# A graph layer by counted and gathered neighbour sums: 65 of 156 sub-blocks counted instead of 61, offsets read as packed words, each step's count product opened two slots later, and a rearranged prologue

### What does this kernel compute?

```python
# x (6250, 128); src, dst (100000,), dst sorted; edge_attr (100000, 128); W (128, 384); b (128,)
h = jnp.maximum(_layernorm(x, axis=-1), 0.0)
agg_src  = jax.ops.segment_sum(h[src], dst, num_segments=6250)
agg_edge = jax.ops.segment_sum(edge_attr, dst, num_segments=6250)
out = x + jax.nn.relu(jnp.concatenate([h, agg_src, agg_edge], axis=1) @ W.T + b)
```

### What does the change do?

- The steps count 3, 2, 3, 2, ... sub-blocks: 65 counted instead of 61, so 325 count tiles instead of 305 and 91 gathered sub-blocks (455 indirect DMAs) instead of 95 (475). The tables are 140 and 98 columns wide instead of 144 and 106: 13 applies of either width instead of 9 and 17.
- The bases and offsets of a step are packed three to a word by VectorE in the prologue, loaded as up to eight words and unpacked in register arithmetic; the loads are made in the middle of the step before.
- The apply opens in slot 2 instead of slot 0 and ends by slot 25 instead of 28; its addition to the accumulator is issued ahead of the joins of the last sub-block of a step, and the count tiles end by slot 28.
- ScalarE clears the far columns of the table after the fourth copy instead of ahead of the first.
- In the prologue the third bf16 part is made by VectorE instead of GpSimd, the clearing of half the accumulator moves from GpSimd to VectorE's start, the identifiers are copied after chunk 5 instead of after all, and GpSimd reads the flag before it waits for the stored table.

```diff
-COUNTED = tuple(2 + (i % 3 == 0) for i in range(STEPS))
+COUNTED = tuple(3 - i % 2 for i in range(STEPS))
...
-NC = {15: 144, 10: 106}
-SLACK = 22
+NC = {15: 140, 10: 98}
+SLACK = 15
...
-APPLY = [min(NT * PARTS, NT * PARTS * k // (SPS * J - 2)) for k in range(SPS * J + 1)]
+APPLY_FROM, APPLY_TO = 2, (SPS - 1) * J
+COUNTS_TO = SPS * J - 2
+LOAD_AT = 2
+APPLY = [min(max(NT * PARTS * (k - APPLY_FROM) // (APPLY_TO - APPLY_FROM), 0), NT * PARTS) for k in range(SPS * J + 1)]
+COUNTS = [[min(n * k // COUNTS_TO, n) for k in range(SPS * J + 1)] for n in TILES]
...
+        def tile_off(words, c):
+
+            return (words[(c - 1) // 3] >> (8 * ((c - 1) % 3))) & 127
+
+        def sub_base(words, s):
+
+            return words[0] if s == 0 else words[0] + ((words[1 + (s - 1) // 3] >> (8 * ((s - 1) % 3))) & 255)
...
-            for c in range(NCH):
-                tiles = slice(*CHUNKS[c])
-                pool.wait_ge(mid_ready, c + 1)
-                pool.tensor_tensor(parts[:, tiles, 2, :], split(c), parts[:, tiles, 1, :], ALU.subtract
-                                   ).then_inc(parts_ready, 1)
-                if c == 0:
-                    pool.memset(acc[:, 1, :], 0.0).then_inc(acc_zero, 1)
-
             pool.wait_ge(flag_ready, 1)
+            general = pool.value_load(flag[0:1, 0:1], min_val=0, max_val=1)
             pool.wait_ge(h_stored, 16 * (NCH + 1))
-            general = pool.value_load(flag[0:1, 0:1], min_val=0, max_val=1)
...
+                if c == IDS_AFTER:
+                    copy_ids()
             second_part(NCH - 1)
...
                     act.wait_ge(counted, k + 1)
-                    if c == 0:
+                    if c == 0 and i >= 2:
+                        act.wait_ge(applied, i - 1)
+                    if c == CLEARED_AT:
                         act.wait_ge(cleared, i + 1)
...
                 for i in range(STEPS):
-                    clear(i)
-                    offs = offsets(i)
+                    words = words_next
                     for c in range(TILES[i]):
-                        copy_counts(i, c, None if c == 0 else offs[c - 1])
+                        if c == CLEARED_AT:
+                            clear(i)
+                        if c == CLEARED_AT + 2 and i + 1 < STEPS:
+                            words_next = offsets(i + 1)
+                        copy_counts(i, c, words)
...
-            link(dve.memset(outside[:, :], -1.0))
+            dve.memset(outside[:, :], -1.0)
+            link(dve.memset(acc[:, 1, :], 0.0))
...
+            def third_part(c):
+
+                tiles = slice(*CHUNKS[c])
+                dve.wait_ge(mid_ready, c + 1)
+                dve.tensor_tensor(parts[:, tiles, 2, :], split(c), parts[:, tiles, 1, :], ALU.subtract).then_inc(parts_ready, 1)
+            between = {0: (low,), 1: (floats,), 2: (high, falls_in_rows), 3: (far_rows,), 4: (far_steps,), 5: (far_tail,)}
             moments(0)
             for c in range(NCH):
                 if c + 1 < NCH:
                     moments(c + 1)
                 scales(c)
-                if c in between:
-                    between[c]()
+                for f in between.get(c, ()):
+                    f()
+                if c > 1:
+                    third_part(c - 2)
                 if c > 0:
                     residue(c - 1)
...
-                last_base = None
+                def words_of(i):
+
+                    subs = (*bases(packed[0:1, i, 0:1], N - 1, "it is an edge's dst, which names a node"),
+                            *bases(packed[0:1, i, 1:3], 2 ** 24 - 1, "each is made of three numbers below 256"))
+                    return subs, bases(packed[0:1, i, 3:3 + (TILES[i] + 1) // 3], 2 ** 24 - 1,
+                                       "each is made of three numbers below 256")
+                words_next, step_base = words_of(0), {}
                 for i in range(STEPS):
-                    first = bases(sub_base[0:1, i * SPS:(i + 1) * SPS], N - 1, "each is an edge's dst, which names a node")
-                    offs = bases(tile_off[0:1, i, 1:TILES[i]], CB - CW,
-                                 "the general path is taken where a tile's offset is over its limit")
+                    sub_words, tile_words = words_next
+                    step_base[i] = sub_words[0]
                     for p in range(SPS):
                         n = i * SPS + p
-                        for c in range(TILES[i] * p // SPS, TILES[i] * (p + 1) // SPS):
+                        if p == SPS - 1 and i > 0:
+                            add_apply(i - 1, step_base[i - 1], n)
+                        for c in range(COUNTS[i][p * J], COUNTS[i][(p + 1) * J]):
                             if c > 0:
-                                join(i, c, offs[c - 1])
+                                join(i, c, tile_words)
                             if TILE0[i] + c + CHOTS < TILE0[STEPS]:
                                 count_hot(TILE0[i] + c + CHOTS)
-                        if p == SPS - 1 and i > 0:
-                            add_apply(i - 1, last_base, n)
-                        add_sub(n, first[ORDER[COUNTED[i]][p]])
+                        if p == LOAD_AT and i + 1 < STEPS:
+                            words_next = words_of(i + 1)
+                        add_sub(n, nc.s_assert_within(sub_base(sub_words, ORDER[COUNTED[i]][p]), 0, N - 1,
+                                                      skip_runtime_bounds_check_because="it is an edge's dst"))
...
                         for j in range(J):
                             at = p * J + j
-                            for c in range(TILES[i] * at // slots, TILES[i] * (at + 1) // slots):
+                            for c in range(COUNTS[i][at], COUNTS[i][at + 1]):
                                 count(TILE0[i] + c)
                             if i > 0:
-                                if at == 0:
+                                if at == APPLY_FROM:
                                     open_apply(i - 1)
                                 apply(i - 1, APPLY[at], APPLY[at + 1])
```

More of the change, by code:

```diff
@@ L41 @@
 HI_DVE = (3, 4, 6)
+IDS_AFTER = 5
 J = 5
@@ L71 @@
 PARTS = 3
-NC = {15: 144, 10: 106}
-SLACK = 22
+NC = {15: 140, 10: 98}
+SLACK = 15
 CLEAR = {n: v - 2 * SLACK for n, v in NC.items()}
 CB = max(NC.values())
+CLEARED_AT = 4
+assert all((CLEARED_AT + 1) * (CW - 1) < v for v in CLEAR.values())
+NPACK = 8
+SUB_MID, SUB_SLACK = 200, 55
 ESLOTS = 5
@@ L128, in gnn_program @@
         lo_t = sb("lo_t", [P, ROWS * TPR], FP32)
-        sub_base = sb("sub_base", [1, SUBS], I32)
-        tile_off = sb("tile_off", [1, STEPS, CT], I32)
+        packed = sb("packed", [1, STEPS, NPACK], I32)
         next_first = sb("next_first", [ROWS, 1], I32)
         gaps = sb("gaps", [ROWS, TPR], FP32)
-        offs_far = sb("offs_far", [1, STEPS], FP32)
+        offs_far = sb("offs_far", [1, 2, STEPS], FP32)
         ident = sb("ident", [P, P], FP32)
@@ L164, in gnn_program @@
         tile_base = lent[0:1, 4 * ROW:4 * ROW + TPR * ROWS].bitcast(I32)
+        past_splits = gathered[:, :, :, :].rearrange("p k j f -> p (k j f)").bitcast(FP32)[:, SPLITS * CH * F:]
+        offs = past_splits[0:1, 0:TPR * ROWS].rearrange("a (i t) -> a i t", t=SPS * J)
+        part_packed = falls[0:1, 0:STEPS * NPACK].rearrange("a (i k) -> a i k", k=NPACK)
         splits = gathered[:, :, :, :].rearrange("p k j f -> p (k j f)").bitcast(FP32)[:, 0:SPLITS * CH * F].rearrange(
@@ L445, in second_part, with copy_ids @@
                 act.copy(parts[:, slice(*CHUNKS[c]), 1, :], split(c)).then_inc(mid_ready, 1)
+            def copy_ids():
+                act.wait_ge(wt_ps, 1)
+                act.copy(wt[:, :, :], win_ps[:, 0, 0:3 * F].rearrange("p (k f) -> p k f", k=3)).then_inc(wt_ready, 1)
+                for n, arr in enumerate((rel_t, rel_t, code_t, code_t, lo_t, lo_t)):
+                    act.wait_ge(ids_t, n + 1)
+                    o = arr[:, 0:ROWS * TPR].rearrange("p (r c) -> p c r", c=TPR)[:, (n % 2) * J:(n % 2) * J + J, :]
+                    act.copy(o, count_ps[:, n % 4, 0:J * ROWS].rearrange("p (c r) -> p c r", r=ROWS)).then_inc(ids_copied, 1)
             root(0)
@@ L488, in offsets @@
                 def offsets(i):
+                    words = (TILES[i] + 1) // 3
                     return nc.values_load_multi_w_load_instructions(
-                        tile_off[0:1, i, 1:TILES[i]], engines=[act.engine], min_val=0, max_val=CB - CW,
-                        skip_runtime_bounds_check_because="the general path is taken where a tile's offset is over its limit")[1]
+                        packed[0:1, i, 3:3 + words], engines=[act.engine], min_val=0, max_val=2 ** 24 - 1,
+                        skip_runtime_bounds_check_because="each is made of three numbers below 256")[1]
                 def clear(i):
                     n = TILES[i]
-                    if i >= 2:
-                        act.wait_ge(applied, i - 1)
```

(63 more changed lines are left out.)

### What does the profiler show before the change?

How to read it: one execution, slowest core, us unless ns; L and a number is a source line. 1 busy time by engine, 2 the same in 40 slices (tenths; PEclk the granted TensorE clock), 3 DMA queues, 4 the chain that set the end, 5 groups by cost and what they waited for, 6 DMA issues and landing times.

```text
span 727.8 us, 20260 instructions
## 1 busy us (share of the span) xinstructions
PE 599.1 (82%) x7806; PEld 562.4 (77%) x7806; DVE 391.7 (54%) x1421; ACT 303.3 (42%) x420; POOL 499.4 (69%) x501
## 2 busy tenths in 40 slices
PE   1001888998899889988988889888898989888997
PEld 1001778888898889888988888888898889888897
DVE  4996534445446444554564546544744564365327
ACT  3925433344435343444354444435534553345300
POOL 7373777777777777777777777777777777777100
PEclk9999988989999889989999999989999999899999
DMA  9046555655565556555655566555655655555157
GB/s 234 2 138 210 160 150 156 170 151 156 166 173 166 151 151 169 153 151 169 172 159 161 162 179 162 161 154 168 175 154 165 170 168 168 147 167 159 41 148 207
DMA packets 80589, 115.11 MB, mean 158 GB/s; under 512 B 24407, under 2 KB 51199, under 8 KB 80491
## 3 DMA queue, kind: packets, MB, share of 16 engines
q1 hardware_dynamic: 57157, 65.86, 30.7%
q0 software_dynamic: 22864, 46.85, 24.3%
q10 hardware_dynamic: 470, 1.06, 0.6%
HBM read 105.73 MB, written 8.00 MB: 156 GB/s over the span
## 4 chain that ended last, share of the span: by engine, by line
PE 70%; DVE 11%; POOL 5%; DMA 4%; issue 4%; ACT 3%; DVEq 3%; ACTq 0%; POOLq 0%; SPq 0%
PE apply_ps L926 27%; PE win_ps L893 22%; PE count_ps L911 11%; PE win_ps L899 5%; POOL gathered L419 4%; ACT counts L512 3%; DVEq L701 2%; DVE hot_code L696 2%; PE turn_ps L832 2%; DMA h<-x 1%; DVE offs_far L601 1%; DVE stats L544 1%; DMA parts<-x 1%; DVE counts L729 1%; PE count_ps L984 1%
## 5 line engine op out<-in xcount | busy, mean ns | idle before, releaser
L419 POOL DMA_INDIRECT gathered<-h_table,gather_idx x475 | 459.7, 968 | 151.7 <-issue 146.5
L926 PE MATMUL apply_ps<-counts,parts 128*128 128x106 bf16 (+1 forms) x3822 | 329.7, 223 | 50.0 <-DVE acc L722 48.7
L512 ACT CAST counts<-count_ps 128x600 f32 (+1 forms) x305 | 210.3, 690 | 357.9 <-PE count_ps L911 355.5
L926 PEld LDWEIGHTS apply_ps<-counts,parts 128*128 128x128 bf16 x3822 | 272.3, 106 | 78.9 <-issue 50.8
L893 PE MATMUL win_ps<-hot,edge_rows 128*128 128x64 f32 x1560 | 271.1, 289 | 7.6 <-issue 7.6
L893 PEld LDWEIGHTS win_ps<-hot,edge_rows 128*128 128x128 f32 x1560 | 228.9, 204 | 8.6 <-issue 7.9
L729 DVE TENSOR_TENSOR counts<-counts,count_ps 128x50 f32 x279 | 103.0, 369 | 204.0 <-ACT counts L512 196.5
L911 PE MATMUL count_ps<-hot_code,hot_lo 128*128 128x325 bf16 x610 | 144.6, 321 | 3.0 <-DVE counts L729 3.0
L696 DVE TENSOR_SCALAR hot_code<-iota_h,code_t 128x650 bf16<-128x650 f16 x305 | 124.6, 409 | 0.1
L695 DVE TENSOR_SCALAR hot_lo<-iota_h,lo_t 128x128 bf16<-128x128 f16 x305 | 80.4, 264 | 66.1 <-PE count_ps L911 53.3
L899 PE MATMUL win_ps<-hot,gathered 128*128 128x64 bf16 x1425 | 89.6, 198 | 3.7 <-DMA gathered<-h_table,gather_idx 3.7
(11 more groups left out here) (87 smaller groups left out, 220.5 us busy)
## 6 DMA issues: line engine op xcount, KB each, us to landing
edge_rows<-edge_attr SPq DMA_DIRECT2D x156, 320.0 KB
gathered<-h_table,gather_idx POOLq DMA_INDIRECT x475
h_table<-parts SPq DMA_DIRECT2D x5, 768.0 KB
out<-h SPq DMA_DIRECT2D x12, 256.0 KB
h<-x SPq DMA_DIRECT2D x5, 512.0 KB, 9.9
h_table<-parts SPq DMA_DIRECT2D x1, 576.0 KB
edge_rows<-dst ACTq DMA_DIRECT2D x1, 390.0 KB
edge_rows<-src ACTq DMA_DIRECT2D x1, 390.0 KB
```

What stands on the lines that cost most here:

```text
L419: pool.indirect_dma_start(gathered[:, slot, j, :], None, h_dram, bass.IndirectOffsetOnAxis(ap=gather_idx[:, g, j:j + 1], axis=0)).then_inc ...
L512: act.copy(o.rearrange("p (a q) w -> p a q w", a=2), count_ps[:, 2 * (k % 2):2 * (k % 2) + 2, 0:HALF].rearrange("p a (q w) -> p a q w", w= ...
L926: last = pe.matmul(apply_ps[:, 0:n], parts[:, m // PARTS, m % PARTS, :], counts[:, i % 2, m // PARTS, 0:n], start=m == 0, stop=m == NT * P ...
```

### How fast was the old version?

| | |
|---|---|
| median of 3 runs | 732.35 us |
| the profiled execution's own time | 729.57 us |
| its span | 727.8 us |
| PE busy | 599.1 us (82%) |
| PEld busy | 562.4 us (77%) |
| DVE busy | 391.7 us (54%) |
| ACT busy | 303.3 us (42%) |
| POOL busy | 499.4 us (69%) |
| mean granted TensorE clock | 0.943 of full speed |
| chain that ended last | PE 70%, DVE 11%, POOL 5%, DMA 4%, issue 4%, ACT 3%, DVEq 3% |

### Faster or slower?

The edit saved 5.6% of the run time.

The changed kernel takes 689.23 us (median of 4 runs, 688.64 to 692.84) against 732.24 us before (median of 4 runs): ratio 0.9438, 95% interval 0.9403 to 0.9472, 43 us faster.

What follows compares the result with a forecast made beforehand. The prediction took TensorE and GpSimd as almost level before and GpSimd as setting the end after. Its sum was 732.35 - 30 (gathers and waiting) - 4 (start) = 698, a little less if gaps shrink: 697 us, range 687 to 710.

Steps and rivals of the forecast that it cites:

- GpSimd issues without a break and will set the end, and some of TensorE's gain turns into waits for gathered rows: Main loop: 455 gathers at 1.26 us need 573 us whatever TensorE does, so TensorE partly waits for gathered rows.
- 20 gathers less, -25 us: GpSimd's gathers in the main loop: 20 fewer of them save 25 us.
- 5 us of waiting for TensorE comes back on GpSimd: Main loop: GpSimd may win back its 5 us of waiting for TensorE, making its saving -30 us.
- Nothing for the tail: After the last gather: the prediction's sum held no term for this stretch.
- TensorE loses nearly the whole 47 us and gains 11 us of work, -36 us: Main loop: step-head waits of 47.2 us nearly vanish; count matmuls +9, wide applies +6, row matmuls -4; -36 us.
- The three small operations of 9.4 us are slowed by GpSimd: Prologue: three small operations of 9.4 us, taken as slowed by GpSimd's work beside them, should become cheap.
- 4 was forecast: Prologue: the start of the gathers was counted at -4 us.
- The rival of 736 us: Every step's count tiles: new counts load VectorE and ScalarE, TensorE stalls two more microseconds; 736 us; slower by over 0.2%: 0.04.

### Why was the prediction right, and where two of its terms were not?

The main cause of the 43 us: two limits stood level, and the change moved both. TensorE's stream (its work in order, with its waits and its clock), which carried a wait of 2 us at the head of each step and behind most of these a stretch at the slow clock, fell from about 721 us to 685 us (measured with about a fifth of the gathers left out), and GpSimd's line of gathers became 20 gathers of 1.27 us and 3.8 us of start shorter. Either alone gives little: with the new schedule alone the old kernel took 718.65 us, 10 us less, as 57.8 us of waits for gathered rows came up; with a fifth of its gathers left out and nothing else it took 721.35 us, 8 us less; with both, 651.86 us. Everything but the schedule took 777.47 us, 47 us more than the kernel before. Schedule and count together, without the rest, took 694.25 us.

Point by point:

- *GpSimd issues without a break and will set the end, and some of TensorE's gain turns into waits for gathered rows.* Right, but by a hair. It issued a gather every 1.27 us in both kernels, and 20 gathers more in the changed kernel cost 24 us; yet a fifth of the gathers less gave only 4 us (685.24 us, one run), and TensorE waited for rows for only 5.6 us. The prediction never priced TensorE's stream as a whole, so it could not say how near that limit lay. By busy share GpSimd, 69% before, looked free: each gather is followed by 0.30 us that no row calls busy or waiting. The Trainium skill, "Perfetto Trace Analysis", section "Identifying the Most-Contended Engine", calls occupancy also a fair measure, for GpSimd, of how close to its limit it is. Here it would have misled, and the cadence was the measure.
- *20 gathers less, -25 us.* -25.0 us by the timeline; with 61 counted in the changed kernel the time went up by 24 us.
- *5 us of waiting for TensorE comes back on GpSimd.* It did not: the cadence did not change, 1.272 and 1.273 us. None of those waits was over 0.3 us, the length of the gap that follows every gather anyway.
- *Nothing for the tail.* This term was missing, and with the 5 us above it makes the 7 to 8 us between the forecast of 697 us and the measured 689 us. TensorE had run behind the gathers in the kernel before: its last apply opened at 691.3 us, 17 us after the last gather. Relieved of its hole it follows them closely, with 5 us there, and the stretch from the last gather to the end fell from 53.9 to 41.8 us; with the schedule alone it fell to 42.7 us. The lines for this were in the trace before.
- *TensorE loses nearly the whole 47 us and gains 11 us of work, -36 us.* With a fifth of the gathers left out its stream did fall by 36 us (721.35 to 685.24), 3.8 us of it the prologue's, but that is luck: two wrong terms cancel. The schedule was worth 69.5 us, because the clock stood at 1.2 GHz behind the waits: half of the 69.5 us was busy time (34.6 us); the forecast took the row's 99 and 81 ns per apply as the price of the work, when part of it was the price of the clock (86 and 69 ns after, and the narrow table's 98 columns cost 69 ns against 70 ns for 106 columns at the high clock in the old kernel with the new schedule and fewer gathers). The other work was not +11 us but about +37: 16 us for the 20 tiles, and 21 us for packed words and the clear's new place, which the prediction put at nothing. By the chain these last stand not on TensorE but on the engines that feed it, ScalarE and VectorE with their register work; clear and words were not run apart.
- *The three small operations of 9.4 us are slowed by GpSimd.* Right, as far as the trace shows. They ran while GpSimd subtracted and cleared; with GpSimd idle two like them took 0.24 us, though those read fp32 and not int32. A clean pair is another `tensor_scalar`, on 80x2 fp32 in both kernels: 1.93 us beside a subtraction of GpSimd, 0.22 us without. The Trainium skill, "SBUF — State Buffer", section "Who interferes with whom", says that VectorE's `tensor_scalar` in a two-port mode and a GpSimd instruction exclude each other for a whole instruction. By that rule the operations would end with an instruction of GpSimd, and the trace agrees: the one on 80x2 and GpSimd's subtraction both end at 53.2 us, and the three end at 46.1 us, where the first of GpSimd's two subtractions from 43.9 us on ends. That they ran in such a mode no row shows. VectorE's lead was partly given back: it was done with its sixth residue (the input of the third bf16 part) 6 us earlier, and then ScalarE copied the identifiers ahead of the last parts. The start of the gathers moved by 3.8 us where 4 was forecast.
- *The rival of 736 us: TensorE stalls two more microseconds at the count tiles of every step.* It came true in a small part: waits at the count tiles were 16.7 us in the changed kernel against 3.0 us, where the rival needed about 50.

The trace lines behind the tail, the last apply, with all its 147 matmuls in a row, before and after:

```profile
691.32 7.02 PE L926 MATMUL apply_ps<-counts,parts 128*128 128x106 bf16 x147 [1.50 <-DVE acc L722]
...
649.78 6.53 PE L969 MATMUL apply_ps<-counts,parts 128*128 128x98 bf16 x147 [1.43 <-ACT counts L525]
```

The trace lines behind the prologue. Before, VectorE and GpSimd:

```profile
36.62 9.45 DVE L601 TENSOR_SCALAR offs_far<-tile_off 1x9 f32<-1x9 int32 x3
```

```profile
36.13 2.44 POOL L384 TENSOR_TENSOR parts<-gathered,parts 128x1024 bf16<-128x1024 f32 x1
38.52 5.42 POOL L387 MEMSET acc<- 128x6394 f32 x1
43.91 4.19 POOL L384 TENSOR_TENSOR parts<-gathered,parts 128x1024 bf16<-128x1024 f32 x2
51.06 2.12 POOL L384 TENSOR_TENSOR parts<-gathered,parts 128x1024 bf16<-128x1024 f32 x1 [2.97 <-ACT parts L445]
...
51.29 1.93 DVE L611 TENSOR_SCALAR tail_rel<-tail_rel,tail_first_f 80x2 f32<-80x2 f32 x1
```

After, VectorE, with GpSimd idle from 33.3 us; the last line is its wait for ScalarE:

```profile
40.55 0.24 DVE L618 TENSOR_SCALAR offs_far<-gathered 1x13 f32<-1x13 f32 x2
...
46.86 0.22 DVE L639 TENSOR_SCALAR tail_rel<-tail_rel,tail_first_f 80x2 f32<-80x2 f32 x1
...
58.18 0.96 DVE L659 TENSOR_TENSOR parts<-gathered,parts 128x768 bf16<-128x768 f32 x1 [4.28 <-ACT parts L456]
```

### What carries over to other kernels?

When one engine is busy and another issues at an even pace, find each one's time alone by taking load from the other: here 721 us (gathers loosened) and 719 us (TensorE loosened) stood level before, against 652 us with both, and a repair of 69.5 us on one side showed as 10 us until the other side was shortened too. Where TensorE waits briefly but often, look at its granted clock behind the waits, and price its work from stretches at the high clock. Price also what the change moves onto the engines that feed it: here 21 us that the forecast put at nothing. And an addition that frees a buffer belongs ahead of work on which it does not depend in an in-order engine's stream.

### What was unexpected of the hardware?

- A wait of 1.8 us was followed by about 7 us of TensorE at 1.2 GHz, and ten of twelve such waits by 2 to 7 us of it; over the kernel before the mean clock was 0.943, and 0.994 once the waits for the addition and nearly all for gathered rows were gone. With the same matmuls that was 34.6 us of busy time.
- An indirect DMA of 128 rows kept a pace of 1.27 to 1.28 us in five kernels whose TensorE streams differed, with 0.97 us busy and 0.30 us that appears as a gap of no cause.
- A VectorE `tensor_scalar` on 80x2 elements took 1.93 us beside a GpSimd subtraction and 0.22 us without; three on 8 or 9 elements took 9.45 us beside GpSimd.
